# The last mixture-of-experts stage of a two-block model: experts addressed by register, products interleaved, sums formed by TensorE

## What was changed

- Token mean: the four reductions on VectorE are gone. TensorE sums the tokens of each latitude over the partitions (`token_sum`), for part 3 from the centred values with the reciprocal root in the moving operand (`rmean`).
- Routing: the experts are chosen from the logits of the second softmax, before its exponential; the last softmax, of two values, is a Tanh of their difference.
- Experts: the up weights are no longer copied; TensorE loads the expert's number into a register and addresses `f1s` by it. Biases and down weights are still prepared by VectorE and GpSimd, the biases ahead of the rest.
- Down products: one group per hidden tile instead of one per eight latitudes, issued between the up products. `FY` names the four banks of the result.
- Last normalisation: down weights and down bias are centred over the output channels (`centre_down`), so that the sum with the normalised tokens has mean zero and VectorE forms no mean. For parts 2 and 3 the tokens are added by TensorE (`ffn_residual`). VectorE multiplies by gamma for all parts; GpSimd adds to `res` for parts 0 and 1, VectorE for 2 and 3.
- The turning of part 3 goes through tiles of its own (`xsL`, `ML`), the first two additions of beta go ahead of the convolution's end, and the counts of `keep_clock` differ.

```diff
-KEEP = {"input": 8, "DFT": 3, "L1": 12, "X3": 6, "conv": 4, "choice": 8, "gates": 2, "bias": 1}
+KEEP = {"input": 8, "DFT": 3, "L1": 8, "conv": 4, "L2": 10, "choice": 4}
...
+    tab[:, C_SIGN:] = (0.5, -0.5)
...
-        msum = Wm[1][:, E1 * HID:E1 * HID + 4 * C].rearrange("p (k c) -> p k c", c=C)
         wdT, bia = Wm[2][0:E1, 0:P], Wm[2][:, P:P + C]
+        rmean = lg0[:, :, 0:B]
+        xsL = regG[:, 6528:7040].bitcast(F16).rearrange("p (t a c) -> p t a c", t=PAIR, a=2)
         f2 = regL[:, 7680:8192].rearrange("p (e c) -> p e c", c=C)
-        f1x = regG[:, 6528:7552].bitcast(F16).rearrange("p (b k a n) -> p b k a n", b=B, k=2, a=2)
         f2x = regG[:, 7552:8064].rearrange("p (b k c) -> p b k c", b=B, k=2)
...
+        ML = M1.bitcast(F16)
+        RT = PC[:, CH:2 * CH]
+        FY = [PC[:, i * CH:(i + 1) * CH] for i in (0, 2, 3, 1)]
...
-        BY_ROOT = ("P0", "X3", "L2", "L3", "Z1", "Z2", "Z3")
+        BY_ROOT = ("P0", "X3", "L2", "L3", "Z2", "Z3")
...
-            step(v.tensor_scalar(row(3), PC[0:B, 0:E1], float(H * W), None, ALU.mult))
-            step(v.reciprocal(row(11), row(3)))
-            step(v.tensor_scalar(row(11), row(11), CAP, 1.0, ALU.mult, ALU.min))
+            step(v.reciprocal(row(11), RT[0:B, 16:24]))
+            step(v.tensor_scalar(row(11), row(11), CAP / (H * W), 1.0, ALU.mult, ALU.min))
             step(v.tensor_tensor(row(3), row(2), row(11), ALU.mult))
             softmax_in(row(3), 3)
+            step(v.max(row(11), row(3)))
+            v.max_index(ridx[:, :], row(11), row(3)).then_inc(choice_ok, 1)
+            dve.wait_ge(choice_ok, 1)
+            first = []
+
+            def first_bias(b):
+                first.append(dve.value_load(ridx[b:b + 1, 0:1], min_val=0, max_val=E1 - 1))
+                v.tensor_copy(f1bx[:, b, 0:1], f1b[:, bass.ds(first[b], 1)]).then_inc(f1b_ok0, 1)
+
+            first_bias(0)
             dve.wait_ge(rt_exp, 4)
             step(softmax_out(row(5), row(6), 3))
-            step(v.max(row(11), row(6)))
-            step(v.max_index(ridx[:, :], row(11), row(6)))
-            softmax_in(row(11, 2), 6)
-            dve.wait_ge(rt_exp, 6)
-            step(softmax_out(row(8, 2), row(12, 2), 6))
+            step(v.max(row(12), row(6)))
+            v.tensor_tensor(rc[:, 7:8], rt[:, 12, 0:1], rt[:, 12, 1:2], ALU.subtract).then_inc(pair_dif, 1)
             step(v.tensor_copy(rc[:, 8:10], ridx[:, 0:2]))
             io = tab[0:B, C_IOTA:C_IOTA + E1]
-            step(v.tensor_scalar(row(13), io, rc[:, 8:9], rt[:, 12, 0:1], ALU.is_equal, ALU.mult))
-            step(v.tensor_scalar(row(14), io, rc[:, 9:10], rt[:, 12, 1:2], ALU.is_equal, ALU.mult))
-            step(v.tensor_tensor(row(9), row(13), row(14), ALU.add))
+            v.tensor_scalar(row(13), io, rc[:, 8:9], None, ALU.is_equal)
+            v.tensor_scalar(row(14), io, rc[:, 9:10], None, ALU.is_equal)
+            first_bias(1)
+            dve.wait_ge(pair_th, 1)
+            step(v.tensor_scalar(row(15, 2), tab[0:B, C_SIGN:C_SIGN + 2], rc[:, 10:11], 0.5, ALU.mult, ALU.add))
+            step(v.tensor_scalar(row(13), row(13), rt[:, 15, 0:1], None, ALU.mult))
+            v.scalar_tensor_tensor(out=row(9), in0=row(14), scalar=rt[:, 15, 1:2], in1=row(13), op0=ALU.mult, op1=ALU.add)
             v.tensor_tensor(row(10).rearrange("p (b k) -> p b k", k=2),
                             eye4[:, :].rearrange("p (b k) -> p b k", k=E1)[:, :, 0:2],
-                            rt[:, 12, 0:2].unsqueeze(1).to_broadcast([B, B, 2]), ALU.mult).then_inc(rt_ok, 1)
+                            rt[:, 15, 0:2].unsqueeze(1).to_broadcast([B, B, 2]), ALU.mult).then_inc(rt_ok, 1)
+            first_bias(2)
+            first_bias(3)
             dve.wait_ge(rt_ps, 5)
-            step(v.tensor_copy(tws[:, 0:2 * B], PC[:, CH:CH + 2 * B]))
-            v.tensor_copy(wdT[:, :], PC[0:E1, 0:P]).then_inc(rt_ok, 1)
-            dve.wait_ge(f2_in, 16)
+            v.tensor_copy(wdT[:, :], RT[0:E1, P:2 * P]).then_inc(rt_ok, 1)
+            v.tensor_copy(tws[:, 0:2 * B], RT[:, 24:24 + 2 * B]).then_inc(rt_ok, 1)
+            dve.wait_ge(rt_ok, 5)
             for b in range(B):
-                e = dve.value_load(ridx[b:b + 1, 0:1], min_val=0, max_val=E1 - 1)
-                v.tensor_copy(f1x[:, b, 0, :, :], f1s[:, :, bass.ds(e * HID, HID)])
-                v.tensor_copy(f1bx[:, b, 0:1], f1b[:, bass.ds(e, 1)])
-                v.tensor_scalar(f2x[:, b, 0, :], f2[:, bass.ds(e, 1), :].rearrange("p a c -> p (a c)"),
+                v.tensor_scalar(f2x[:, b, 0, :], f2[:, bass.ds(first[b], 1), :].rearrange("p a c -> p (a c)"),
                                 tws[:, 2 * b:2 * b + 1], None, ALU.mult).then_inc(sel_ok0, 1)
             dve.wait_ge(rt_ps, 6)
-            step(v.tensor_copy(bia[:, :], PC[:, 0:C]))
-            v.tensor_tensor(xh3, xh3, bia[:, :].unsqueeze(1).to_broadcast([P, NT, C]), ALU.add).then_inc(rt_ok, 1)
-            dve.wait_ge(rt_ok, 5)
+            v.tensor_copy(bia[:, :], RT[:, 2 * P:2 * P + C]).then_inc(rt_ok, 1)
+            dve.wait_ge(rt_ok, 6)
+            for k in (2, 3, 0, 1):
+                tokens = xh3[:, k * PAIR:(k + 1) * PAIR, :]
...
             down(NP_ * E0 - 2)
             down(NP_ * E0 - 1)
             back(NP_ - 1)
+            def token_sum(k):
+
+                for j in range(PAIR):
+                    last = mm(RT[0:C, 0:B], xh3[:, k * PAIR + j, :], tab[:, C_MEAN:C_MEAN + B],
+                              start=(k == 0 and j == 0), stop=False)
+                return last
+
+            pe.wait_ge(t_ok, 2 * NP_ * E0)
+            token_sum(0)
             keep_clock(KEEP["L1"])
             turn("L1")
-            keep_clock(KEEP["X3"])
+            token_sum(1)
             turn(f"X{NP_ - 1}")
             keep_clock(KEEP["conv"])
             conv_last()
-
-            turn("L2")
-            pe.wait_ge(ysb_ok, NP_)
-            pe.wait_ge(msum_ok, 4)
...
-                last = mm(PC[0:C, 0:B], msum[:, k, :], tab[:, C_MEAN:C_MEAN + B], start=(k == 0), stop=(k == 3))
+            keep_clock(KEEP["L2"])
+
+            pe.wait_ge(ln_xh, ln_use["L2"] + 1)
+            token_sum(2)
+            pe.wait_ge(rmean_ok, 1)
+            for j in range(PAIR):
+                last = mm(RT[0:C, 0:B], xc[ln_set["L3"]][:, j, :], rmean[:, j, :], start=False, stop=(j == PAIR - 1))
             last.then_inc(rt_ps, 1)
             pe.wait_ge(rt_ok, 1)
-            mm(PC[0:B, CH:CH + E1], meanT[:, :], wr[:, :], start=True, stop=True).then_inc(rt_ps, 1)
+            mm(RT[0:B, 8:16], meanT[:, :], wr[:, :], start=True, stop=True).then_inc(rt_ps, 1)
+            turn("L2")
             pe.wait_ge(rt_ok, 2)
-            mm(PC[0:B, 0:E1], ones[0:B, 0:B], rt[:, 2, :], start=True, stop=True).then_inc(rt_ps, 1)
-            turn("L3")
+            mm(RT[0:B, 16:24], ones[0:B, 0:B], rt[:, 2, :], start=True, stop=True).then_inc(rt_ps, 1)
+            pe.wait_ge(xL_lo, 1)
+            pe.wait_ge(m1_free, m1_use[f"Y{NP_ - 1}"] + 1)
+            for j in range(PAIR):
+                last = nc.tensor.transpose(ML[:, j * P:(j + 1) * P], xsL[:, j].rearrange("p a c -> p (a c)"), eye16[:, :])
+            last.then_inc(xL_ps, 1)
             keep_clock(KEEP["choice"])
-            pe.wait_ge(rt_ok, 3)
-            mm(PC[:, CH:CH + 2 * B], ones[0:B, :], rt[:, 10, :], start=True, stop=True).then_inc(rt_ps, 1)
-            mm(PC[0:E1, 0:P], rt[:, 9, :], spread[:, :], start=True, stop=True).then_inc(rt_ps, 1)
-            keep_clock(KEEP["gates"])
-            pe.wait_ge(rt_ok, 4)
-            mm(PC[:, 0:C], wdT[:, :], f2b[:, :], start=True, stop=True).then_inc(rt_ps, 1)
-            keep_clock(KEEP["bias"])
-            pe.wait_ge(m0_free, m0_use["L3"] + 1)
+            pe.wait_ge(choice_ok, 1)
+            pe.wait_ge(m0_free, m0_use["L1"] + 1)
+            chosen = {}
 
             def ffn_hidden(n):
                 half, b, k = n // 8, n % 8 // 2, n % 2
                 if half == 0:
-                    pe.wait_ge((sel_ok0, sel_ok1)[k], b + 1)
+                    chosen[b, k] = pe.value_load(ridx[b:b + 1, k:k + 1], min_val=0, max_val=E1 - 1)
                 if n >= 4:
                     pe.wait_ge(fh_ok, n - 3)
                 bank = PA[:, (n % 4) * CH:(n % 4 + 1) * CH]
                 xv = XT3[:, half * 16:half * 16 + 16, b * W:(b + 1) * W]
-                mm(bank, f1x[:, b, k, 0, :], xv, start=True, stop=False)
-                mm(bank, f1x[:, b, k, 1, :], xv, start=False, stop=True).then_inc(fh_ps, 1)
-
-            def ffn_down(i):
-
-                pe.wait_ge(fh_ok, 8 * (i // 2) + 8)
-                for h in range(8 * i, 8 * i + 8):
-                    for k in range(2):
-                        for b in range(B):
-                            last = mm(PC[32 * b:32 * b + 32, h * C:(h + 1) * C],
-                                      hidF[i // 2 * 8 + b * 2 + k][:, h % 16 * W:(h % 16 + 1) * W], f2x[:, b, k, :],
-                                      start=(k == 0), stop=(k == 1))
```

(265 more changed lines are left out.)

## The computation

```python
def _ln(v, eps):            # over the last axis, no affine part
    return (v - mean(v)) / sqrt(var(v) + eps)

x = x + L0_conv(_ln(x, 1e-6))          # spherical convolution
t = tokens(x); t = t + L0_ffn(_ln(t, 1e-5))    # 16 experts, two per token
x = x + L1_conv(_ln(x, 1e-6))          # 3x3 convolution, 64 -> 64
t = tokens(x); t = t + L1_ffn(_ln(t, 1e-5))    # below; the change is here

def L1_ffn(x, Wr, br, W1, b1, W2, b2, gamma, beta):   # x: (4, 1024, 64), 8 experts, hidden 128
    logits = jnp.mean(x, axis=1) @ Wr + br            # one routing per batch, from the token mean
    routing_weights = jax.nn.softmax(logits, axis=-1)
    expected_loads = routing_weights.sum(axis=0) * (N / B)
    scale = jnp.where(expected_loads > capacity, capacity / expected_loads, 1.0)
    routing_weights = jax.nn.softmax(routing_weights * scale, axis=-1)
    top_w, top_i = jax.lax.top_k(routing_weights, 2)
    top_w = jax.nn.softmax(top_w, axis=-1)
    h = gelu(x @ W1[e] + b1[e])                       # for the two chosen experts of the batch
    y = h @ W2[e] + b2[e]
    out = sum over the two of top_w * y
    return layer_norm(out + x) * gamma + beta
```

## The kernel as it stood

| | |
|---|---|
| median of 3 runs | 361.67 us (357.21 to 362.42) |
| the profiled execution | 360.19 us, its span 357.6 us |
| busy share of the span | TensorE 81%, VectorE 74%, GpSimd 61%, ScalarE 54% |
| granted TensorE clock, mean of the span | 0.938 |

### Its profile

One profiled execution on the slowest core, in us unless ns is written; L12 is line 12 of the kernel. 1 busy time (PEld: TensorE's weight loads), 2 busy tenths in 40 slices (PEclk: granted clock), 3 DMA queues, 4 the chain that ended last, 5 costly groups with the idle time before them and its releaser, 6 DMA issues.

```text
span 357.6 us, 7164 instructions
## 1 busy us (share of the span) xinstructions
PE 290.5 (81%) x2694; PEld 148.7 (42%) x2694; DVE 265.6 (74%) x499; ACT 193.4 (54%) x285; POOL 219.9 (61%) x191
## 2 busy tenths in 40 slices
PE   2873687759899798998998998998999987368940
PEld 2863576734233232332442332542323556354540
DVE  5758536789879968889657889549998465966496
ACT  3759928446466355655635654635464636336941
POOL 8940661100997599785968785964979930073073
PEclk9996889869999999999999999999999999857996
DMA  6999430003973475540664430864331000000002
GB/s 174 427 422 369 171 135 27 1 0 110 379 282 121 132 286 203 187 132 12 227 268 159 172 122 3 270 249 136 119 117 59 2 3 0 2 0 1 4 33 88
DMA packets 14841, 50.10 MB, mean 140 GB/s; under 512 B 2644, under 2 KB 3544, under 8 KB 13400
## 3 DMA queue, kind: packets, MB, share of 16 engines
q1 hardware_dynamic: 14808, 49.66, 38.6%
HBM read 48.34 MB, written 1.31 MB: 139 GB/s over the span
## 4 chain that ended last, share of the span: by engine, by line
PE 43%; DVE 15%; ACT 4%; issue 3%; DVEq 0%; POOL 0%; ACTq 0%; POOLq 0%
PE PC L684 12%; PE PA L670 6%; PE PA L671 5%; PE PA L674 4%; PE PA L675 3%; PE PC L636 3%; DVE Wm L1366 2%; PE PC L674 2%; PE PC L675 1%; DVE stats L1175 1%; PE PC L797 1%; ACT Wm L988 1%; DVE Wm L1176 1%; PE PA L788 1%; DVE stats L1182 1%
## 5 line engine op out<-in xcount | busy, mean ns | idle before, releaser
L1104 POOL TENSOR_TENSOR regL<-Wm 128x512 f32<-128x512 f32 x114 | 149.9, 1347 | 55.2 <-DVE Wm L1366 34.5
L988 ACT ACTIVATE Wm<-PA,inv 128x512 f32<-128x512 f32 x128 | 87.2, 688 | 85.9 <-PE PA L671 85.6
L1366 DVE SCALAR_TENSOR_TENSOR Wm<-PA,inv,Wm 128x512 f32<-128x512 f32 x86 | 63.1, 744 | 27.1 <-ACT Wm L988 23.9
L684 PE MATMUL PC<-regL,w 128*64 128x512 f32 x256 | 68.6, 616 | 2.8 <-ACT regL L942 1.9
L670 PE MATMUL PA<-regL,w1s 128*128 128x512 f16 x128 | 49.6, 388 | 0.5 <-ACT Wm L988 0.5
L671 PE MATMUL PA<-regL,w1s 128*128 128x512 f16 x128 | 49.0, 383 | 0.0
L1366 DVE SCALAR_TENSOR_TENSOR Wm<-PC,inv,Wm 128x512 f32<-128x512 f32 x42 | 31.2, 744 | 11.8 <-ACT Wm L988 10.9
L674 PE MATMUL PA<-regL,w2s 128*128 128x512 f16 x86 | 33.1, 385 | 3.2 <-DVE Wm L1366 3.2
L670 PEld LDWEIGHTS PA<-regL,w1s 128*128 128x128 f16 x128 | 12.7, 99 | 55.2 <-ACT Wm L988 44.3
L675 PE MATMUL PA<-regL,w2s 128*128 128x512 f16 x86 | 33.0, 384 | 0.0
L684 PEld LDWEIGHTS PC<-regL,w 128*64 128x64 f32 x256 | 12.9, 134 | 30.0 <-issue 23.8
(11 more groups left out here) (226 smaller groups left out, 533.2 us busy)
## 6 DMA issues: line engine op xcount, KB each, us to landing
Wm<-gate_rows SPq DMA_DIRECT2D x63, 512.0 KB, 4.2
Wm<-in_modes SPq DMA_DIRECT2D x8, 1024.0 KB, 15.6
Wm<-in_w SPq DMA_DIRECT2D x2, 1024.0 KB, 6.1
res<-in_x SPq DMA_DIRECT2D x4, 256.0 KB, 4.0
w2s<-in_pct_inv SPq DMA_DIRECT2D x1, 1024.0 KB, 15.6
out<-res SPq DMA_DIRECT2D x4, 256.0 KB, 2.5
w1s<-in_pct_fwd SPq DMA_DIRECT2D x1, 512.0 KB, 6.0
w<-in_w SPq DMA_DIRECT2D x1, 512.0 KB
```

The lines of the kernel that those rows point to most:

```text
L684: last = mm(yp[C * half:C * half + C, :], w3[:, e, :], hid[(2 * it + half) % HSL], start=(e == 0), stop=(e == E0 - 1))
L988: acti(ssb[u % 4], h1p[u % 2], ACT.Silu, scale=inv[:, S_W1:S_W1 + 1]).then_inc(silu_ok, 1)
L1104: nc.gpsimd.tensor_tensor(hid[u % HSL], tsb[u % 4], gbc[it % RING][:, half * CH:(half + 1) * CH], ALU.mult).then_inc(hid_ok, 1)
L1366: v.scalar_tensor_tensor(out=tsb[u % 4], in0=h2p[u % 3], scalar=inv[:, S_W2:S_W2 + 1], in1=ssb[u % 4], op0=ALU.mult, op1=ALU.mult).then_in ...
```

## Timing with the edit

New time over old: 1.0354, so slower.

| | before | after |
|---|---|---|
| median of the runs | 360.72 us (357.21 to 362.42) | 373.41 us (371.49 to 374.73) |
| ratio, 95% interval | | 1.0354 (1.0305 to 1.0402) |
| the profiled execution, its span | 360.19, 357.6 us | 374.73, 372.9 us |
| TensorE busy, instructions | 290.5 us, 2694 | 316.1 us, 2740 |
| VectorE busy | 265.6 us | 259.8 us |

The change makes the kernel slower by 3.5%. I had forecast 358.3 us and a range up to 362.0.

The account below looks back on a forecast made before the run. The prediction took the last 45 us as a chain, nearly all on the path. It summed 1.6 us lost and 4.9 us won to 3.3 us net of 361.67 us: 358.3 us, range 353.5 to 362.0.

Parts of the forecast that it names:

- The step that failed: Before the first complete bank: all products there take about 12 us at full clock; first sum at 337.5 instead of 335.86.
- The strongest way to a slower time: Register loads and waits stop TensorE's queue at the lower clock; first bank at 342, then 363 us; no separate chance given.
- The token mean: Mean ahead of the choice: two reductions of about 1 us go, sixteen products replace them; gain only about 0.6 us.
- the choice of experts: In routing: choosing before the exponential takes out that round and saves about 2 us.
- The first up product: After the choice: with a register it follows by about 1.5 us, not 5.0; start at 320.4, six us earlier.
- The last normalisation: From first sum to last write: about 14 us instead of 18.9, through fewer means, centrings and VectorE sums.
- The net sum: Whole kernel: 1.6 us lost, 4.9 us won, 3.3 us net of the median of 361.67 us.

## Looking back

### Why the prediction was wrong

**The main cause.** The kernel is 12.7 us slower because the down products, the products with the second expert weights, lost their overlap. Each has 32 hidden columns and so fills one of four groups of 32 result partitions, picked by the batch. Before, consecutive products went to four different groups and 64 took 1.99 us. After, the 16 products of a hidden tile all go to one group, and 16 take 1.97 us. All 256 took 8.3 us before and take 29.8 us after, nearly all of it on the path: the stretch from the first up product to VectorE's first sum grew from 9.4 to 26.3 us, that sum starts at 348.65 us instead of 335.86, and the last banks come at 363.7. In the kernel before, the batch loop moved outward by itself turned 1.99 us into 6.4 to 6.7 and the time of the kernel from 360.1 into 375.3 us; with two batches in turn 64 products took 3.5 us; and the new kernel with the batch innermost again (which also moves the pieces later and completes the first bank with fewer of them), called the reordered kernel below, took 0.65 us for 16 products and 355.1 us in all (ratio to the kernel before 0.9855, 0.98 to 0.9909).

The overlap of the kernel before is what the Trainium skill describes in "TensorE: Matmul & The Clock Gate", under "Why this matters for your kernels": outputs at different partitions 32j land in distinct column groups and run concurrently, with 2.38 times for three products of 512 columns. The traces here agree, with 3.4 times for four groups (6.68 us against 1.99) and 1.9 times for two (6.68 against 3.51).

**The step that failed.** The prediction put everything that precedes the first complete bank at "about 12 us at full clock", and priced the down products in it at the old 1.99 us for 64. That price belongs to an order of issue, not to a shape. It counted ten pieces of 16 products ahead of that bank, 5.0 us at 0.5 each; the trace has seven and a half there, at 1.9 us each, so 14.3 us. That is about the whole error of this stretch: from the first up product to the first sum it forecast 17.1 us, and 26.3 were measured. Seven more pieces follow the last up product and take 12.1 us, where the old price gives 3.5. The diff showed it: the partition slice of the result depends on the batch, and the batch had been the innermost loop. The profile's duration of one instruction, 219 ns, could not show it, since it is the same in both kernels; the length of a row of such instructions in the timeline and its count could (128 in 1.99 us, 15.5 ns each, while one lasts 219). The strongest way to a slower time in the prediction, register loads that stop TensorE's queue, was not the reason: TensorE did become the limit, but the reordered kernel has the same register loads and its first sum stands at 334.13 us.

**The token mean** was to give 0.6 us and **the choice of experts** about 2 us. From the first addition of the convolution to the expert index the kernel took 16.80 us before and 12.96 after: 3.8 us, more than the two together. The first part, up to the end of the product of the mean, gave 1.5 us (11.54 to 10.00). Two reductions of VectorE are gone from it, and only eight of the sixteen new products stand on the path, 1.11 us for them; in the reordered kernel, at a lower clock, they took 1.88 us and this part gave 0.8. The second part gave 2.3 us (5.26 to 2.96). Half a round of softmax is gone, and so is a delay: the scaling of the first softmax took 1.04 us before, while GpSimd added beta, and 0.22 us after, with GpSimd idle. That GpSimd was the reason of this delay is read from the rows and was not tested.

**The first up product** was to follow the choice by 1.5 us instead of 5.0. It follows by 1.58 us instead of 5.19, as forecast. It was to start at 320.4 us and started at 322.35, because 2.5 us were lost ahead (the next point) and 0.9 us were scatter of the profiled executions, against 1.4 us more won than forecast.

**The clock** ahead of the change's main part was missed. The prediction took the stretch before the last convolution as unchanged. Token sums (16 instructions with four moving columns each, 1.09 us) stand where `keep_clock` products stood, and the mean granted clock between 300 and 305 us fell from 1.00 to 0.56; the convolution's first 33 products took 3.42 us instead of 2.13, and the stretch lost 2.5 us. With the `keep_clock` products back in the reordered kernel that clock went from 0.67 to 1.00, the stretch from 11.8 to 11.2 us and the time from 355.1 to 353.8 us. The ranges of the two overlap a little (354.03 to 355.65, 353.38 to 354.31), and 0.6 of the 1.6 us between their profiled spans lies ahead of the edit, so the gain is about 1 us, and surer in its sign than in its size.

**The last normalisation** was to take 14 us from the first sum to the end of the last write, 18.9 us before. In the kernel after it takes 21.4 us, for it waits for down products until 363.7. In the reordered kernel it takes 16.1 us (334.13 to 350.27): the saving is real and 2 us smaller than forecast. The rows there show part of why: VectorE waits 1.5 us for the second of GpSimd's powers, which takes 2.1 us, and its next multiplication, beside an addition of GpSimd, takes 1.76 us instead of 0.69.

**The net sum** was 3.3 us faster. With the loop order put right the kernel is 5.0 us faster (360.13 to 355.09 on the same chip). One price, off by a factor of nearly four, turned the sign. That the rest comes near the forecast is in part luck. Against the kernel before, the profile of the reordered kernel lost 1.3 us ahead of the convolution's first addition, where nothing was forecast; its first up product came 6.7 us earlier from there, where 6.0 were forecast; from that product to the first sum it took 13.8 us, not 17.1; and the normalisation won 2.7 us, not 4.9. These errors cancel.

### What to carry to other kernels

Products that use a quarter of TensorE's columns were cheap here only in rotation: keep the index that picks the result's group of 32 partitions innermost, and when a change regroups such products "by tile", look first at what that does to consecutive result partitions. Take the price of a packed product from the length of a row over its count, and ask whether the new order keeps that ratio; the mean duration of one instruction is blind to it. Where small products replace idle-filling ones, read the granted clock of the stretch behind them before counting the exchange as free.

### What the runs showed of the hardware that I had not expected

- The time of the same 64 products (128 instructions, 32 stationary and 64 moving columns, float32) with four, two and one column groups in turn: 1.99, 3.51 and 6.68 us at full clock.
- With one column group in turn an instruction cost 50 ns when the two experts of a latitude followed each other (6.37 us for 128; 52 ns in the first group), and 54 ns when the latitudes of one expert did (the last 224 in 12.11 us). What makes the difference was not tried.
- A switch between the down products, of 32 columns, and the up products, of 128, seems to have a price of its own: in the reordered kernel a piece of 32 instructions shows 0.58 us in the chain of waits and one of 64 shows 1.03 to 1.07, so about 0.1 us is fixed, and the first up product behind a piece takes 0.32 us there where its neighbours take 0.22. The Trainium skill says in "TensorEngine Tiling (Array Packing)", "Key Properties", that changing the tiling mode drains TensorE; the rows agree in direction, and no run here isolates it.
